# Regrouping TensorE's side jobs in a head-by-head attention loop: output turns, projection and shift copies

**Profile.** How to read it: one execution, slowest core, us unless ns; L and a number is a source line. 1 busy time by engine, 2 the same in 40 slices (tenths; PEclk the granted TensorE clock), 3 DMA queues, 4 the chain that set the end, 5 groups by cost and what they waited for, 6 DMA issues and landing times. The chain is left out here.

```text
span 1834.8 us, 38111 instructions
## 1 busy us (share of the span) xinstructions
PE 1335.0 (73%) x11992; PEld 900.4 (49%) x12004; DVE 1192.2 (65%) x3539; ACT 904.5 (49%) x2028; POOL 702.2 (38%) x1135
## 2 busy tenths in 40 slices
PE   0658888677658886668887597569997456499991
PEld 0314444345324443324443364369997243499991
DVE  2959885245858885868895244476665673766663
ACT  0328777332326765337787233127775332077661
POOL 0501110301526666401110402157776343477771
PEclk9959999689859998869999698699999686799996
DMA  7552220000542220642220000001111301011115
GB/s 208 164 174 72 66 70 20 1 1 0 196 151 72 73 73 3 209 137 72 63 72 11 1 1 23 23 15 50 48 52 38 92 1 46 3 46 47 51 49 143
DMA packets 157794, 120.84 MB, mean 66 GB/s; under 512 B 22906, under 2 KB 133640, under 8 KB 157612
## 3 DMA queue, kind: packets, MB, share of 16 engines
q1 hardware_dynamic: 138780, 94.37, 17.4%
q0 software_dynamic: 9216, 17.85, 3.5%
q10 hardware_dynamic: 9616, 6.34, 1.2%
HBM read 65.12 MB, written 53.48 MB: 65 GB/s over the span
## 5 line engine op out<-in xcount | busy, mean ns | idle before, releaser
L792 ACT ACTIVATE arena<-ps 128x512 f32<-128x512 f32 (+1 forms) x768 | 396.9, 565 | 96.2 <-PE ps L696 92.3
L840 DVE TENSOR_REDUCE arena<-ps 128x2 f32<-128x512 f32 x512 | 320.7, 678 | 76.2 <-PE ps L683 73.5
L683 PE MATMUL ps<-arena 48*128 48x256 bf16 (+1 forms) x1536 | 251.4, 279 | 96.9 <-DMA arena<-k_parts 82.6
L696 PE MATMUL ps<-arena 50*128 50x256 bf16 (+1 forms) x1536 | 228.8, 269 | 7.3 <-DMA arena<-arena 7.1
L683 PEld LDWEIGHTS ps<-arena 48*128 48x128 bf16 x1536 | 108.9, 97 | 220.9 <-DMA arena<-k_parts 83.7
L720 PE MATMUL ps<-arena 128*25 128x256 f32 (+1 forms) x3072 | 195.6, 373 | 3.2 <-POOL arena L618 0.6
L836 DVE CUSTOM_DVE_ANT_0 arena<-ps,maskb 128x128 bf16<-128x128 f32 (+1 forms) x512 | 147.7, 350 | 41.9 <-PE ps L683 40.3
L1485 POOL DMA_INDIRECT results<-arena x144 | 148.6, 1032 | 58.8 <-issue 40.2
L1475 POOL DMA_INDIRECT arena<-normed,arena x144 | 144.5, 1004 | 54.5 <-issue 35.4
L611 POOL COPY arena<-arena 128x72 f32<-128x72 f32 x192 | 40.7, 248 | 316.1 <-PE ps L720 316.0
L414 PE MATMUL ps<-cst,arena 128*128 128x128 f32 x288 | 58.8, 338 | 140.6 <-POOL arena L401 99.6
(11 more groups left out here) (226 smaller groups left out, 2653.9 us busy)
## 6 DMA issues: line engine op xcount, KB each, us to landing
q_rows<-arena SPq DMA_DIRECT2D x72, 256.0 KB, 3.3
k_parts<-arena SPq DMA_DIRECT2D x72, 256.0 KB, 3.6
arena<-q_rows SPq DMA_DIRECT2D x192, 96.0 KB, 2.3
arena<-k_parts SPq DMA_DIRECT2D x192, 96.0 KB, 2.4
arena<-results SPq DMA_DIRECT2D x16, 512.0 KB, 7.2
arena<-arena SPq DMA_DIRECT2D x384, 2.0 KB
normed<-arena SPq DMA_DIRECT2D x16, 256.0 KB, 2.3
arena<-normed,arena POOLq DMA_INDIRECT x144, 2.6
```

What stands on the lines that cost most here:

```text
L683: ins = t.matmul(bank(S1, n, at)[:, rows_at[qt][0]:rows_at[qt][1]], qr[k, n % RO, j // 2, qt * P:(qt + 1) * P], kr[k, n % RO, j // 2, keys ...
L696: ins = t.matmul(bank(S2, n, j)[:, cols_at[kt][0]:cols_at[kt][1]], kr[k, n % RO, j // 2, kt * P:(kt + 1) * P], qr[k, n % RO, j // 2, queries],
L792: a.activation(probs[:, j // QH, j % QH, 0:w], bank(S2, n, j)[:, 0:w], ACT.Exp, scale=SCALE)\
L840: last = v.tensor_reduce(to, bank(S1, n, at).rearrange("p (q k) -> p q k", q=2), AX.X, ALU.max)
```

**Starting point.**

| what | value |
|---|---|
| median of 3 runs | 1834.64 us (1833.76 to 1838.59) |
| the profiled execution | 1836.48 us, its span 1834.8 us |
| PE busy, whole span | 1335.0 us (73%) |
| DVE busy, whole span | 1192.2 us (65%) |
| ACT busy, whole span | 904.5 us (49%) |
| POOL busy, whole span | 702.2 us (38%) |

**Computes.**

```python
# sublayers 1 and 3 (the attention inside _L0_ffn_ref), no mask
scores = jnp.einsum('bhqd,bhkd->bhqk', q, k) / np.sqrt(dk)
attn = jax.nn.softmax(scores, axis=-1)
o = jnp.einsum('bhqk,bhkd->bhqd', attn, v)
o = o.transpose(0, 2, 1, 3).reshape(B, S, D) @ Wo
x = x + o
# sublayer 2 (_L0_attn_ref), causal, one k and one v for all heads
scores = jnp.einsum('bhtd,bsd->bhts', q, k) / jnp.sqrt(jnp.float32(D))
scores = jnp.where(mask[None, None], scores, -jnp.inf)
probs = jax.nn.softmax(scores, axis=-1)
attn = jnp.einsum('bhts,bsd->bhtd', probs, v)
return attn.transpose(0, 2, 1, 3).reshape(B, T, C) @ Wo + bo
```

**Modification.** All edits lie in `attention()`. In an odd unit `turn_all` moves from behind head 3 to behind head 1, directly ahead of the second half of `values`, which itself moves from behind head 2 to behind head 1. `turn_max` and `turn_heads` move from behind head 5 to behind head 4, with `turn_max` first. `project` of a sequence moves from the odd unit to the next even unit, behind `turn_heads`; the one of the last sequence but one comes after the loop. The first half of `values` moves from behind head 7 to behind head 6. GpSimd's `split`, ScalarE's copies and VectorE's `add`, `invert` and `normalise` move with them. The copy of the tokens and the projection share the PSUM tile `FIN`, and `turn_heads` takes over two waits.

```diff
-                        if j == 3 and n + 2 < NO:
+                        if j == 2 and n + 2 < NO:
                             split(n + 2)
...
                     pe.wait_ge(s["pv_sb"], n + 1)
                     wait_past(pe, s["otok"], n)
+                    wait_past(pe, s["ot"], n // 2)
+                    wait_past(pe, s["added"], (n - 1) // 2 if n == NO - 1 else 0)
...
                 for n in range(NO):
-                    b = (n - 3) // 2 if n % 2 == 1 and n >= 3 else None
+                    even = n % 2 == 0
                     for j in range(OH):
...
-                        if j == 2 and n >= 1:
+                        if j == 1 and not even and n >= 3:
+                            turn_all((n - 3) // 2)
+                        if j == 1 and n >= 1:
                             values(n - 1, 1)
-                        if j == 3 and b is not None:
-                            turn_all(b)
-                        if j == 5 and n >= 1:
-                            if b is not None:
-                                pe.wait_ge(s["ot"], b + 1)
-                            turn_heads(n - 1)
-                            if b is not None:
-                                project(b)
-                        if j == 5 and n + 2 < NO:
-                            turn_max(n + 2)
-                        if j == 7:
+                        if j == 4:
+                            if n + 2 < NO:
+                                turn_max(n + 2)
+                            if n >= 1:
+                                turn_heads(n - 1)
+                            if even and n >= 4:
+                                project((n - 4) // 2)
+                        if j == 6:
                             values(n, 0)
                 values(NO - 1, 1)
+                pe.wait_ge(s["otok"], NO - 1)
+                project(B - 2)
                 turn_heads(NO - 1)
                 turn_all(B - 1)
                 project(B - 1)
...
-                        if j == 5 and n + 2 < NO:
+                        if j == 1 and n % 2 == 1 and n >= 3:
+                            copy_heads((n - 3) // 2)
+                        if j == 2 and n >= 1:
+                            copy_values(n - 1)
+                        if j == 4 and n + 2 < NO:
                             copy_shift(n + 2)
-                        if j == 3 and n >= 1:
-                            copy_values(n - 1)
-                        if j == 4 and n % 2 == 1 and n >= 3:
-                            copy_heads((n - 3) // 2)
...
+                        if j == 5 and n >= 1:
+                            if n % 2 == 0 and n >= 4:
+                                add((n - 4) // 2)
+                            invert(n - 1)
                         if j == 6 and n >= 1:
-                            if n % 2 == 1 and n >= 3:
-                                add((n - 3) // 2)
-                            invert(n - 1)
-                        if j == 7 and n >= 1:
                             normalise(n - 1)
+                add(B - 2)
                 invert(NO - 1)
                 normalise(NO - 1)
                 add(B - 1)
```

**Predicted.** VectorE's back-to-back reductions were taken to set the pace in the unmasked stages. Savings of 10 us per unmasked stage and 5 us in the causal, 25 us, minus about 1 us per stage, gave 22 us: 1813 us, range 1799 to 1831.

**After the run.** New time over old: 1.0298, so slower.

The changed kernel takes 1888.17 us (median of 4, 1883.45 to 1901.57) against 1835.08 us (median of 4, 1833.76 to 1838.59): ratio 1.0298, 95% interval 1.0244 to 1.0352. It is slower by 53 us, where 22 us less was forecast. The profiled execution took 1883.45 us, its span 1881.7 us, at a mean granted clock of 0.864 (0.877 before).

The account below looks back on a forecast made before the run.

Parts of the forecast that it names:

- The regrouping shortens the unmasked stages by about 10 us each.: Even unit's break, unmasked stages: VectorE starves 0.4 to 0.5 us instead of 1.15, about 0.7 us in some 15 pairs.
- the 66 short waits for a free bank: Unmasked attention: TensorE's short waits in 160 us, taken to show that VectorE's back-to-back reductions set the pace.
- The causal stage gives 5 us.: Causal stage: 0.3 to 0.4 us less per pair, as turn_max now waits first for split, behind GpSimd's mask.
- The projection and addition behind the loop cost about 1 us per stage.: After each stage's loop: the projection and addition that now follow it take back about 1 us per stage.
- Moving everything one head earlier costs nothing by itself.: Whole attention loop: the forecast sum has no term for side jobs moving a head earlier.
- The strongest way to the other side: turn_max and first value break wait longer: 0.3 us net in each of 96 units, near 1845 us; slower overall 0.07.

**Why the prediction was wrong.**

The forecast was 1813 us, 22 us less; measured were 1888.17 against 1835.08 us, 53 us more.

**The main cause.** The side jobs were moved a head earlier as one block, and so the first half of `values` went from behind head 7, the unit's last, to behind head 6, ahead of the last column scores. With that job alone put back behind head 7, the changed kernel took 1843.2 us, 45 us less, and its three attention stages 570.3 us in place of 609.9 (568.5 before). Two consumers hang on those last column scores:

- The second half of `values`, in the next unit, needs the last head's exponential and, in the causal stage, its mask. Before, the first half of `values` (0.85 to 1.06 us) and three heads' scores stood between; now only two heads' scores do. TensorE's wait there for the mask went from 0.6 to 12.9 us over the three stages, that for the exponential from 0.3 to 7.0 us, and ScalarE's wait for column scores from 92.3 to 162.3 us. With the first half put back they are 0.8, 0 and 122.5 us.
- SyncE issues loads and then shift stores once those scores are done, and its issues fill most of a unit (from 261.69 to 267.57 us in one of 6.1 us). The wait of column scores for that DMA rose from 7.1 to 13.3 us. With the stores issued ahead of the loads the kernel took 1871.33 us, and the two unmasked stages gave back 10.5 us: all that they had lost against the kernel before (8.1 us), and about half of what putting the first half of `values` back gives them (19.2 us). The causal stage gave back nothing, so this chain is not its cause.

**Step by step.**

- *The regrouping shortens the unmasked stages by about 10 us each.* The direction was right, the size too large, and the mechanism held in part. With the new grouping but every job left at its old head, a run of 1830.99 us against 1830.88 before, these stages became 7.5 and 5.8 us shorter, and VectorE starved 9.7 us instead of 13.1 in 140 us of the first, in pieces of up to 0.6 us instead of 1.1. It now starves in both units of a pair, not only in the odd one. What the change was to take out, TensorE's wait for a copy in the break, did not go: in the same 140 us it was 14.3 us before (9.3 for the tokens, 5.0 for the values) and 13.5 us in this run, all of it at `turn_max` for the copy of the values. The projection that moves is also longer than was reckoned: its four matmuls (L746) took 0.61 us; 0.44 us is `turn_heads`. And the 66 short waits for a free bank, taken as the sign of VectorE's pace, are those of TensorE's weight loads; the matmuls themselves waited for it 3.7 us over both unmasked stages.
- *The causal stage gives 5 us.* Wrong sign. In the same run it took 10.3 us more (193.6 against 183.3). There `turn_max` goes first and stands for GpSimd's `split`, which stands behind a mask: 24.7 us of wait in 140 us against 2.9 before, with `turn_heads` and `project` only after it. Of the Trainium skill's page "PSUM — Partial Sum Buffer", section "Engine vs sequencer instructions", one sentence bears on this: matmuls start and complete in program order. The changed kernel's trace agrees: the transposes of `turn_heads`, whose input ScalarE had copied by 581.52, began at 582.42, 0.16 us after the matmul that had stood 1.24 us. With `turn_max` last in its break the changed kernel took 1853.69 us, and the causal stage 195.5 instead of 216.6 us. That this wait makes up the 10.3 us was not tested with the jobs at their old heads.
- *The projection and addition behind the loop cost about 1 us per stage.* Near enough: from the last exponential's end to the last addition's end the first stage took 5.1 us before and 5.5 us after.
- *Moving everything one head earlier costs nothing by itself.* This is the step that failed. The move had no term in the sum, which treats the loop as if its heads were alike. They are not: head 7 closes the unit for the mask, for `values` and for SyncE. The old grouping with nothing but that move took 1890.55 us against 1830.88, the whole loss: 9.7 and 9.8 us in the unmasked stages and 23.9 us in the causal one.
- *The strongest way to the other side* named the wait of the second half of `values` for the last exponential and mask, and priced it, with the wait at `turn_max`, at 0.3 us net in each of 96 units. That is 29 us and would end near 1864 us, not at the 1845 us given. Measured were 53 us, or 0.55 us in each unit. It named the right wait, but laid it to the second half's new place; with the second half still behind head 1 and only the first half back behind head 7 that wait was 0.8 us. It also lacked SyncE's chain and the clock.

**The clock.** In the changed kernel's causal stage TensorE's granted clock fell in part: its mean over the stage was 0.85, against 0.96 before. Each row is 10 us, with ScalarE's exponentials (busy, count), then the clock; first four rows of the kernel before, then six of the changed one:

```profile
570.00:580.00 10.00, 6.71 (x15) 1.00 0.30 84
580.00:590.00 10.00, 6.33 (x15) 1.00 0.28 80
590.00:600.00 10.00, 5.48 (x13) 1.00 0.24 68
600.00:610.00 10.00, 6.78 (x16) 1.00 0.22 61
...
570.00:580.00 10.00, 5.74 (x13) 1.00 0.19 54
580.00:590.00 10.00, 5.39 (x13) 1.00 0.27 74
590.00:600.00 10.00, 5.78 (x14) 1.00 0.27 77
600.00:610.00 10.00, 5.82 (x14) 1.00 0.18 49
700.00:710.00 10.00, 4.64 (x12) 0.83 0.19 54
710.00:720.00 10.00, 5.36 (x13) 0.83 0.15 43
```

1.00 is 2.4 GHz; 0.83 is a mixture with 1.2 GHz. In its first four rows the changed kernel has 54 exponentials, where the kernel before had 59, both at 1.00. That is 1.0 us more for each 16 heads, by which the stage would be 16 us longer (an estimate from these counts); it was 33.3 us longer. The other 17 us, by the same estimate, go with the lowered clock: from 566.19 to 615.86 us, at 1.00, sixteen heads took 12.4 us, and from 615.86 to 738.67 us, at a mean of 0.87, they took 13.6 us on average. The same jobs take longer there:

```profile
701.25 0.29 PE L707 MATMUL ps<-identb,arena 128*32 128x128 bf16 x1 [1.24 <-POOL arena L603]
701.47 0.69 PE L733 MATMUL ps<-cst,arena 128*128 128x128 f32 x2
...
701.95 1.06 PE L748 MATMUL ps<-mats,arena 128*128 128x128 f32 x4
```

At the full clock L733 took 0.44 us and L748 0.61 us. Here TensorE had stood 1.24 us. But the kernel with the new grouping at the old heads has the same waits of up to 1.2 us and kept 1.00 from 560 to 700 us. So this wait alone was not enough to lower the clock there. Nor does the wait at `values` explain it alone: with the first half of `values` back, that wait was nearly gone and the clock still fell to 0.83 in some rows between 600 and 680 us (0.90 over the stage). What in the changed kernel tips it, and how the causal loss splits between the wait at `values`, the wait at `turn_max` and the clock, stays open. Each of three edits gives back 20 to 25 us of it: `turn_max` put last in its break, GpSimd's `split` done a head earlier, which both shorten the wait at `turn_max`, and the first half of `values` put back, which removes the wait at `values`. That the wait at `values` costs what it seems to was not shown by itself; the run that put only the second half of `values` back behind head 2 took 1895.88 us, as it made TensorE wait longer for ScalarE's copy.

**What to carry to other kernels.**

When a block of side jobs is moved in an unrolled loop, look not only at the distances between the jobs but at which producer of the unit's end each job passes: here the job moved over the last producer delayed the consumers that wait for the whole unit, the DMA queue too. Within a break, put the job first whose input is sure to be there (here 1853.69 us against 1888.17). Part a change of place from a change of grouping and run each alone before judging either: here the grouping alone is worth nothing in sum (1830.99 us against 1830.88, shorter without a mask and longer with one), and the place alone costs 60 us (1890.55 us).

**What the runs showed of the hardware that was not expected.**

The granted clock fell from 1.00 to a mean of 0.87 in the middle of the causal stage over 123 us, though the program has no matmul more than before; by the estimate above about half of that stage's 33 us goes with it. And a wait that is long in the table need not be the one that costs most: in 140 us of the causal stage TensorE stood 24.7 us at `turn_max` with the new grouping at the old heads, which took the time of before (1830.99 us), and 25.6 us in the changed kernel, which took 53 us more.
